# Expert stage of a fused block: rank levels for rare picks, and a new order of the stage's first passes

**Profile.** One profiled execution on the slowest core, in us unless ns is written; L12 is line 12 of the kernel. 1 busy time (PEld: TensorE's weight loads), 2 busy tenths in 40 slices (PEclk: granted clock), 3 DMA queues, 4 the chain that ended last, 5 costly groups with the idle time before them and its releaser, 6 DMA issues.

```text
span 1284.2 us, 25738 instructions
## 1 busy us (share of the span) xinstructions
PE 1118.9 (87%) x7606; PEld 684.8 (53%) x7607; DVE 954.1 (74%) x2388; ACT 554.8 (43%) x1211; POOL 497.8 (39%) x490
## 2 busy tenths in 40 slices
PE   6649999899899989989989989995279989998984
PEld 2215655566566556556556655654145555555552
DVE  6373785985986897797798698888757756666767
ACT  2515546546634635636535734551412223333321
POOL 0524234333342323324224323221299834444346
PEclk9869999899989989989989989986589989999997
DMA  9101010110101002002001001131534212322235
GB/s 369 47 0 42 1 33 18 35 51 18 34 18 52 26 10 68 18 18 69 18 18 58 28 18 51 36 108 59 172 110 126 76 27 43 47 49 43 39 94 180
DMA packets 62495, 74.79 MB, mean 58 GB/s; under 512 B 11188, under 2 KB 54844, under 8 KB 61636
## 3 DMA queue, kind: packets, MB, share of 16 engines
q1 hardware_dynamic: 55220, 63.64, 15.3%
q0 software_dynamic: 6144, 8.92, 4.2%
q10 hardware_dynamic: 1040, 1.05, 0.2%
HBM read 47.37 MB, written 26.49 MB: 58 GB/s over the span
## 4 chain that ended last, share of the span: by engine, by line
PE 46%; DVE 21%; issue 18%; POOL 8%; ACT 2%; DVEq 2%; DMA 2%; SPq 1%; POOLq 0%; ACTq 0%
PE bank L516 19%; PE bank L1025 7%; PE bank L897 4%; PE bank L1035 3%; PE bank L1059 3%; PE bank L880 2%; POOL arena L1461 1%; PE bank L858 1%; PE bank L889 1%; POOL consts L1453 1%; PE bank L753 1%; DVE arena L1992 1%; PE bank L772 1%; DVE mod L1958 1%; POOL arena L1464 1%
## 5 line engine op out<-in xcount | busy, mean ns | idle before, releaser
L516 PE MATMUL bank<-arena 128*128 128x512 f16 (+3 forms) x2592 | 526.1, 357 | 29.1 <-DVE arena L1854 18.2
L516 PEld LDWEIGHTS bank<-arena 128*128 128x128 f16 (+1 forms) x2592 | 245.8, 100 | 277.8 <-DVE arena L1854 19.1
L1025 PE MATMUL bank<-arena 128*128 x720 | 174.8, 386 | 19.6 <-issue 15.8
L1413 POOL TENSOR_TENSOR arena<-arena 128x512 f32<-128x512 f32 x31 | 39.4, 1271 | 334.6 <-DVE arena L1658 319.7
L1952 DVE SCALAR_TENSOR_TENSOR arena<-bank,gate_w,arena 128x256 f32 x240 | 104.6, 476 | 27.9 <-issue 24.9
L1025 PEld LDWEIGHTS bank<-arena 128*128 x720 | 68.6, 99 | 89.9 <-issue 27.6
L1035 PE MATMUL bank<-arena 128*128 x720 | 88.9, 274 | 1.8 <-issue 1.0
L1035 PEld LDWEIGHTS bank<-arena 128*128 128x128 f16 x720 | 70.2, 98 | 24.6 <-issue 4.8
L897 PE MATMUL bank<-arena 128*128 128x65 f32 x512 | 77.0, 313 | 0.0
L1347 ACT ACTIVATE arena<-bank 128x512 f32<-128x512 f32 x60 | 35.9, 598 | 90.1 <-PE bank L1025 90.1
L1188 ACT ACTIVATE arena<-arena 128x512 f32<-128x512 f32 x32 | 20.2, 632 | 123.9 <-DVE arena L1649 123.9
(11 more groups left out here) (269 smaller groups left out, 2099.2 us busy)
## 6 DMA issues: line engine op xcount, KB each, us to landing
arena<-in_ew SPq DMA_DIRECT2D x32, 384.0 KB, 3.0
arena<-in_x SPq DMA_DIRECT2D x10, 512.0 KB, 5.1
res_dram<-arena SPq DMA_DIRECT2D x9, 512.0 KB, 3.4
arena<-res_dram SPq DMA_DIRECT2D x32, 128.0 KB, 2.1
tok_dram<-arena SPq DMA_DIRECT2D x32, 128.0 KB, 1.9
tok_rows<-arena SPq DMA_DIRECT2D x32, 128.0 KB, 1.8
x_res<-arena SPq DMA_DIRECT2D x32, 128.0 KB, 1.8
arena<-x_res SPq DMA_DIRECT2D x8, 512.0 KB, 4.8
```

Source lines behind the costliest of these rows:

```text
L516: mm = eng.matmul(o, xa if w_moving else wa, wa if w_moving else xa, start=start and n == 1, stop=stop and n == last)
L1025: mm = pe.matmul(o, row_of(w[wi][:, :, at:at + EI]), tok_groups[:, bass.ds(g, 1), xi, k, :, :].rearrange("p g b n -> p (g b) n"), start=(n ...
L1413: nc.gpsimd.tensor_tensor(o, o, mh_g, ALU.mult).then_inc(out_chain, 1)
```

**Timings so far.**

| what | value |
| --- | --- |
| median of 3 runs | 1288.26 us (1286.17 to 1290.35) |
| the profiled execution's own time | 1285.98 us |
| its span in the profile | 1284.2 us |
| TensorE (PE) busy | 1118.9 us, 87% |
| VectorE (DVE) busy | 954.1 us, 74% |
| ScalarE (ACT) busy | 554.8 us, 43% |
| GpSimd (POOL) busy | 497.8 us, 39% |
| VectorE accumulation of the dense slots (L1952) | x240, mean 476 ns: 4 for each of 60 slots |
| VectorE gate by up (L1987) and low part (L1992) | x60 each, mean 687 and 868 ns |
| TensorE of the rare chunks: gate and up (L1059), down (L1067), turn (L1044) | 35.3, 15.7 and 12.9 us, 32 chunks |
| GpSimd issue of the indirect adds (L1493) and gathers (L1482) | x32 each, mean 1587 and 995 ns |

**Reference program.**

```python
h = _layernorm(x) * (1 + ca) + sa
x = x + ga * mixer(h)                      # recurrent mixer, 2 x 2048 tokens, D = 256
h = _layernorm(x) * (1 + cb) + sb
scores = softmax(h @ classifier.T)         # 40 experts: 32 with weights, 8 without
_, topk_idx = top_k(scores + bias, 6)
w = scores at topk_idx * 2.5
out = h * sum(w of the 8 experts without weights)
for e in 32 experts:                       # gate_up 256 -> 2 x 128, down 128 -> 256
    out += w[:, e] * (silu(h @ Wg[e].T) * (h @ Wu[e].T)) @ Wd[e].T
x = x + gb * out
```

**Change tried.**

- A pair is dense from 49 picks on. The rare picks of an expert are ranked in three levels of 16, and a chunk is made only for those levels of an expert that some group reaches; so there are 0 to 96 chunks, counted at run time.
- A mixed pass has two chunks beside each slot; there are as many mixed passes as chunks need. The rows of a chunk are turned one chunk ahead.
- The slots start without the lists of rare rows. Picking the rare rows (6 rounds of maxima and replacements for two halves, where there were 2) is spread over the slots of passes 0 and 1; a matrix product after pass 2 forms the lists. 6 passes run ahead of the mixed ones.
- Experts are split on GpSimd in the order 4 to 15, then, after `slots_ready` and four gathers, 24 to 31, 16 to 23. Items of experts 16 to 31 stand at slot 16 or later (`pad` empty slots if the others are fewer than 16), and wait for all splits.
- Constants of the index work are built in the mixer's last body; the first passes are unrolled in the code of TensorE and VectorE. A few fill-in jobs of the mixer move by one step.

```diff
-FILL = ([], ["q0", "q1"], ["q2", "q3", "k0", "k1"], ["k2", "k3", "gates", "dec"])
+FILL = ([], ["q0", "q1", "q2"], ["q3", "k0", "k1", "k2"], ["k3", "gates", "dec"])
+LEVELS = 3
+CHUNKS = LEVELS * E_R
-        ALONE, MIXED = 5, E_R // UNROLL
+        SCAN, AHEAD = 2, 6
+        SPLIT_FIRST = SCAN + 2
+        PER_PASS = 2 * UNROLL
+        ROUNDS = 2 * LEVELS // SCAN
+        SPLITS = ((1, 4, 0), (6, 8, -2), (4, 6, 2))
+        def split_by(e):
+            return (e | (((e & (E_R // 2)) >> 4) * (E_R // 2 - 1))) + (1 + RING)
 # TensorE
-            pe.wait_ge(slots_ready, 1)
-            run_slots(pe, dense)
+            def mixed(j, jr):
+                codes = load_items(pe, j * UNROLL + (LAG - 1), UNROLL + 1)
+                chunks = load_chunks(pe, jr)
+                for u in range(UNROLL):
...
+                    rare_gate_up(wr, jr, 2 * u)
+                    rare_turn(jr, 2 * u + 1)
+                    pe.wait_ge(mul_done, i + 1)
+                    gate_up(w, g, u, 0)
+                    rare_down(wr, jr, 2 * u)
...
+                    down(w_down_of, (u - 1) % 2, 0)
+                    wr = weights_of(chunks[2 * u + 1])
+                    rare_gate_up(wr, jr, 2 * u + 1)
+                    rare_turn(jr, 2 * u + 2)
+                    gate_up(w, g, u, 1)
+                    rare_down(wr, jr, 2 * u + 1)
+                    pe.wait_ge(acc_done, i * 2 + 2)
+                    down(w_down_of, (u - 1) % 2, 1)
+            for j in range(SCAN):
+                dense(j, split_first)
+            dense(SCAN, split_first)
+            pe.wait_ge(plan_set, 3)
+            for l in range(LEVELS):
+                mm = pe.matmul(bank[:, 7, 0:CHUNK_COLS], spread[:, l, :], chunk_hot[:, l, :], start=(l == 0), stop=(l == LEVELS - 1))
...
+            dense(SCAN + 1, split_first)
+            pe.wait_ge(slots_ready, 1)
+            n_whole, n_mixed = counts_of(pe)
+            for j in range(SPLIT_FIRST, AHEAD):
+                dense(j)
+            pe.wait_ge(weights_ready, E_R + RING)
+            rare_turn(0, 0)
+            with nc.Fori(0, n_mixed, engines=[pe.engine], hint_back_edge=True) as j:
+                mixed(AHEAD + j, j)
+            with nc.Fori(AHEAD + n_mixed, n_whole, engines=[pe.engine], hint_back_edge=True) as j:
+                dense(j, None)
 # GpSimd
-            pool.wait_ge(slots_ready, 1)
-            with pool.Fori(1, E_R // RING) as j:
-                split_experts(j)
+            for lo, hi, off in SPLITS:
+                if off < 0:
...
+                    pool.wait_ge(slots_ready, 1)
+                    for i in range(UNROLL):
+                        gather(0, i, i)
+                with pool.Fori(lo, hi) as j:
+                    split_experts(j, off)
...
+            with nc.Fori(0, n_mixed, engines=[pool.engine], hint_back_edge=True) as j:
+                for i in range(PER_PASS):
+                    pool.wait_ge(y_done, j * PER_PASS + (i + 2))
+                    pool.wait_ge(scattered, j * (PER_PASS * 16) + (i + 1) * 16)
+                    after_wait(UNROLL + 2 * i)
+                    nc.gpsimd.indirect_dma_start(x_res, bass.IndirectOffsetOnAxis(ap=moved_idx[i], axis=0),
+                                                 y_rare[i % UNROLL], None, compute_op=ALU.add).then_inc(scattered, 16)
+                    gather(j, i + UNROLL, UNROLL + 2 * i + 1)
 # VectorE
-            link(nc.vector.tensor_scalar(flags, bank[:, 0, 0:NS], RARE + 0.5, None, ALU.is_gt))
+            link(nc.vector.tensor_scalar(flags, bank[:, 0, 0:NS], LEVELS * RARE + 0.5, None, ALU.is_gt))
+            link(nc.vector.tensor_scalar(pad, bank[:, 3, 1:2], -1.0, float(SPLIT_FIRST * UNROLL), ALU.mult, ALU.add))
+            link(nc.vector.tensor_scalar(pad, pad, 0.0, None, ALU.max))
+            link(nc.vector.scalar_tensor_tensor(posn, late.broadcast_to([P, NS]), pad, posn, ALU.mult, ALU.add))
...
+            link(nc.vector.tensor_scalar(has_level, bank[:, 1, 0:LEVELS], 0.5, None, ALU.is_gt))
+            link(nc.vector.tensor_reduce(n_chunks, has_level, AX.X, ALU.add))
...
-            for r in range(RARE // 8):
-                of, to = (keys, left_keys) if r % 2 == 0 else (left_keys, keys)
-                for c in range(NS):
-                    ins = nc.vector.max(picks[:, c, r * 8:(r + 1) * 8], of[:, c, :])
...
-            dve.wait_ge(slots_ready, 1)
+            def extraction(j):
+                steps = [(k, what, c) for k in range(ROUNDS) for what in ("pick", "drop") for c in range(NS)]
...
+                    if what == "pick":
+                        nc.vector.max(of, keys[:, c, :]).then_inc(extracted, 1)
+                    else:
+                        nc.vector.match_replace(keys[:, c, :], of, keys[:, c, :], 0.0).then_inc(extracted, 1)
+                return run, len(steps) // UNROLL
...
+            for j in range(SCAN):
+                dense(j, extraction(j))
...
+            dense(SCAN)
+            dve.wait_ge(plan_filled, 3)
+            nc.vector.tensor_scalar(rare_list, bank[0:1, 6, 0:CHUNK_COLS], 0.0, None, ALU.add)
+            nc.vector.tensor_scalar(rare_idx, bank[:, 7, 0:CHUNK_COLS], own_row[:, 0:1], float(T), ALU.add, ALU.add).then_inc(slots_ready, 1)
+            dense(SCAN + 1)
```

More of the change, by code:

```diff
@@ L327, in adaln_kernel @@
         places = take(GT)
-        slot_row, slot_spare, slot_group = take(SLOTS), take(SLOTS), take(NS * QUADS)
-        half_of = take(NB)
+        slot_spare, slot_group = take(SLOTS), take(NS * QUADS)
+        half_of, sixteenth, own_expert, own_row = (take(NB) for _ in range(4))
+        assert place[0] <= RING * EW + E_R // 2 * (EW // 2) + 1024
         onehot = take(NS * MAX_ITEMS // 2, F16).rearrange("p (c n) -> p c n", c=NS)
-        ones32 = take(1)
-        flags, incl, posn, ones_c, seldom = (take(NS) for _ in range(5))
-        one16 = take(1, F16)
-        keys = take(NS * GT).rearrange("p (c n) -> p c n", c=NS)
-        left_keys = take(NS * GT).rearrange("p (c n) -> p c n", c=NS)
-        slots, slot_idx, slot_turned = (take(SLOTS) for _ in range(3))
-        last_item = take(NS)
-        assert place[0] <= RING * EW + E_R * EW // 2
+        flags, incl, posn, seldom, rarely = (take(NS) for _ in range(5))
+        most, n_chunks, n_first, before, pad = (take(1) for _ in range(5))
+        is_level, has_level, level_at = (take(LEVELS) for _ in range(3))
+        last_item = take(NS)
+        keys_at = place[0]
+        keys = take(NS * GT).rearrange("p (c n) -> p c n", c=NS)
+        ranks = take(LEVELS * SLOTS)
+        slot_rel = take(LEVELS * SLOTS)
+        CHUNK_COLS = CHUNKS + 16
+        chunk_hot = take(LEVELS * CHUNK_COLS).rearrange("p (l n) -> p l n", l=LEVELS)
+        index_end, place[0] = place[0], keys_at
+        spread = take(LEVELS * P).rearrange("p (l n) -> p l n", l=LEVELS)
+        place[0] = index_end
+        assert place[0] <= RING * EW + 3 * E_R // 4 * (EW // 2)
+        assert place[0] <= RING * EW + E_R * EW // 2
+        place[0] = x_in_at
+        same_expert, slot_row, in_quad, level_floor = take(P), take(SLOTS), take(QUADS), take(LEVELS)
+        ones32, ones_c, one16 = take(1), take(NS), take(1, F16)
+        in_quad0, expert0, early, late = (take(1) for _ in range(4))
+        assert x_in_at >= RING * EW + 3 * E_R // 4 * (EW // 2) and place[0] <= RING * EW + E_R * EW // 2
         place[0] = stage_end
@@ L346, in adaln_kernel @@
         LAG = 2
-        LIST = MAX_ITEMS + LAG + UNROLL + 2
+        rows_in = [take(ROW) for _ in range(UNROLL)]
+        LIST = MAX_ITEMS + LAG + UNROLL + 2 + 4 * UNROLL
         assert LIST % 4 == 0
-        ALONE, MIXED = 5, E_R // UNROLL
         REACH = LAG + UNROLL - 1
-        LEAST = (MIXED + 2) * UNROLL - REACH
+        SCAN, AHEAD = 2, 6
+        SPLIT_FIRST = SCAN + 2
+        PER_PASS = 2 * UNROLL
+        ROUNDS = 2 * LEVELS // SCAN
         items = mod[:, 0:2, :, :].rearrange("p i b d -> p (i b d)").bitcast(I32)
         passes_of = [items[0:1, LIST + i:LIST + i + 1] for i in range(2)]
-        rare_idx = items[:, 512:512 + E_R]
-        last_of = items[0:1, 560:560 + NG]
-        last_slot = mod[:, 1, 0, 64:64 + NG][0:1, :]
+        rare_idx = items[:, 512:512 + CHUNK_COLS]
+        last_of = items[0:1, 640:640 + NG]
+        last_slot = mod[:, 1, 0, 136:136 + NG][0:1, :]
+        rare_list = items[0:1, 656:656 + CHUNK_COLS]
+        moved_idx = [items[:, 776 + i:777 + i] for i in range(PER_PASS)]
         place[0] = 0
-        rows_in = [take(ROW) for _ in range(UNROLL)]
         y_rare = [take(D) for _ in range(UNROLL)]
@@ L573, in mixer_done, with counts_of @@
                 eng.wait_ge(tT_stored[r], NBLK // 2 * 16)
[L578 to L588, removed]
+        def counts_of(eng):
+            n_whole = eng.value_load(passes_of[0], min_val=(AHEAD + 1) * UNROLL, max_val=MAX_ITEMS + REACH + UNROLL) >> 2
+            return n_whole, eng.value_load(passes_of[1], min_val=PER_PASS, max_val=CHUNKS + PER_PASS - 1) >> 3
+        SPLITS = ((1, 4, 0), (6, 8, -2), (4, 6, 2))
```

(156 more changed lines are left out.)

205 lines of the change are left out of this document (113 added, 92 removed).

**Outcome.** The kernel now needs 3.9% less time.

The changed kernel takes 1237.22 us (median of 4 runs, 1235.36 to 1239.67) where the kernel before takes 1288.21 us: a ratio of 0.9605, with a 95% interval of 0.9582 to 0.9628, 51 us less. The span of its profiled execution is 1237.8 us, against 1284.2 us.

The account below looks back on a forecast made before the run. The prediction took TensorE to bound the expert stage from 937 to 1266 us. Terms 9 + 33 + 20 - 13 - 3 - 20 - 5 gave 21 us, or 33 with enough early experts; leaning to 30, it forecast 1258 us, 1216 to 1294.

Parts of the forecast that it names:

- Items that leave the dense set: Expert stage: a higher bound for dense pairs takes away 8 of 55 to 58 items, two passes of 16.6 us, saving 33 us.
- Fewer chunks: Mixed passes: chunks fall from 32 to perhaps 16 to 26, at about 2.1 us each, saving about 20 us.
- the adds to memory: Mixed passes: adds to memory at twice the former rate may hold them, costing 5 us.
- The earlier start: Start of the expert stage: slots no longer wait for the picking of rare rows, saving about 9 us.
- Picking inside the slots: Slots of the expert stage: 24 picking steps of about 0.7 us on an already loaded VectorE, costing 13 us.
- the lists: Expert stage: forming the lists of rare rows costs 3 us; they were expected near 995 us.
- The wait for the splits: Before the mixed passes: GpSimd's splits and gathers end near 1051 us, and TensorE's wait costs 20 us as the mean.
- the good case: Wait before the mixed passes: 8 us if passes 4 and 5 have early experts, against 40 us with late ones.

Follow-up runs that it names:

- both kernels with 60 slots: The kernel before with only the mixer's fill-in jobs moved, 1271.16 us, and the changed kernel with pairs dense from 17 picks on, 1302.88 us.

**Why the direction and the size came out, and which steps were wrong.**

The main cause of the 51 us is the smaller dense set: pairs with 17 to 48 picks left it, the slots fell from 60 to 44, and with the bound put back alone the changed kernel took 1302.88 instead of 1237.22 us, 65.7 us more. The second is not in the expert stage: the moved fill-in jobs of the mixer, alone in the kernel before, took off 19 us (14 to 25). Everything else together cost about 32 us (1302.88 us with the former bound, against 1271.16 us for the kernel before with the moved jobs). So the sum is -65.7 - 18.5 + 31.7 = -52.5 us. It closes by itself, as each term is a difference of two of the four times; against the 51 us it differs because the kernel before took 1289.66 us beside these runs and 1288.21 us beside the changed kernel. The forecast was 1258 us, with a range of 1216 to 1294 us. The direction came out by the forecast's largest term, fewer dense passes. That the time lies in the range is in part luck: a term of half the size, one of the wrong sign and one left out partly cancelled.

- Items that leave the dense set: the mechanism was right, the size half of what it was. Taken as 8 items and 33 us, since the trace before does not show how many pairs lie between 17 and 48 picks; it was 16 slots (at least 13 items) and 65.7 us. The price of a pass, 16.6 us, was right: 16.4 us. The changed kernel ran 11 passes, and its code allows no fewer beside 4 mixed ones; so a still smaller dense set would have taken nothing more off at this number of chunks. That is read from the code, and no run tried it.
- Fewer chunks, about 20 us: wrong in sign. The forecast had 16 to 26 chunks, because experts without a rare pick need none, and priced each by itself. The changed kernel ran 4 mixed passes of 8, so it had 25 to 32; even the 26 of the forecast would have needed 4 whole passes. With the former bound it also ran 4. There were as many chunk places as before, and each was dearer: over the dense passes they cost 70.0 us in 8 passes with one chunk a slot and 87.0 us in 4 passes with two (both kernels with 60 slots), 2.2 and 2.7 us a place. That took 17 us instead of giving 20.
- Why a chunk got dearer: the forecast set 5 us for the adds to memory. Without the adds the kernel took 1234.5 us in its one run, 2.7 us less, and a mixed pass still took 37.1 to 38.1 us. Between the two kernels with 60 slots, TensorE's waits for VectorE ahead of a chunk's products rose from 8.1 to 12.4 us, 4 of the 17 us. Its waits on "issue" rose from 7.8 us in 8 passes (about 1.1 us at a start) to 11.4 us in 4 (2.2 to 2.3 us at a start, and 2.3 us in short ones). The rest is not separated, and none of it was tried by taking it out.
- The earlier start, 9 us: about right. Between kernels with the same mixer the first dense product moved from 925.0 to 917.8 us, 7.2 us.
- Picking inside the slots, 13 us, and the lists, 3 us: too much. Passes 0 and 1 took 24.2 and 20.9 us, and 19.0 and 17.3 us in the kernel with the moved jobs alone, which does not pick there: about 9 us. All that the six passes ahead of the mixed ones cost more, the lists and the wait for the splits in it, was 10.4 us. Still the early start of the slots was given back in full: 7.2 us gained, 10.4 us lost until the mixed passes.
- The wait for the splits, counted as 20 us, 8 us in the good case: 5.07 us, and next to nothing by comparison, as the kernel with the moved jobs alone stood idle for 4.82 us at that place. The order of events was as forecast: GpSimd waited for the lists, but they were there at 983 us, not 995, and its last split ended at 1039.7 us, not 1051. It was the good case: passes 4 and 5 had early experts, and the one wait there that a split ended was of 1.09 us.
- The mixer: no term at all, and it was worth 19 us. The line that moved a few jobs was in the diff, and it was left uncosted. In the kernel before, TensorE waited 3.44 us for VectorE in a body, and the granted clock behind that wait was 0.51, that is 1.2 GHz. With the jobs moved the wait was 0.85 us, the clock 1.00, and the body 2.5 us shorter at the same 690 products. TensorE's waits in the body summed to the same (4.7 and 4.9 us); what fell was the time of the products, from 96.8 to 94.1 us.

The Trainium skill's page "TensorE: Matmul & The Clock Gate", section "Part 1: The HAM clock gate", says that the array's clock is let through at half rate when the engine has been idle and at full rate while it is busy. The trace agrees: 0.51 from 656.30 to 666.30 us, at the end of the wait of 3.44 us and behind it, and 1.00 at the wait of 0.85 us.

One loss is found but not explained. The first pass of the last dense loop, right behind the mixed ones, took 27.5 us in the changed kernel, from its first product to its last, and 24.2 us from start to start with the former bound, where the following passes took 16.4 us; in the kernel before, the pass at that place took 18.0 us. Between the two kernels with 60 slots the passes behind the mixed ones differ by 6.3 us for it, part of the 32 us above. TensorE's rows there, then one of VectorE (changed kernel):

```profile
1194.38 1.68 PE L1066 MATMUL bank<-arena 128*128 x7 [1.56 <-issue]
1198.10 2.10 PE L1066 MATMUL bank<-arena 128*128 x5 [2.03 <-issue]
...
1209.88 2.74 PE L1076 MATMUL bank<-arena 128*128 x12 [4.96 <-DVE arena L2129]
```

```profile
1206.23 0.88 DVE L2076 SCALAR_TENSOR_TENSOR arena<-bank,gate_w,arena 128x256 f32 x2 [5.23 <-issue]
```

So VectorE itself had stood idle for 5.23 us on "issue" before that. Whether the fetching of instructions, the loop's entry or the end of the indirect transfers caused it stays open; without the adds the pass had the same shape, with 4.79 us of "issue" on TensorE.

**What to carry to other kernels.**

Where a cheap and a dear path share a stage, the bound between them moves whole passes, and its worth is a count of the data times the price of a pass; get that count before you price anything finer, and look in the code for a least number of passes that caps it. Work that comes in whole passes is not saved by the piece: 25 chunks need as many passes as 32. Work that is spread into a loop is free only where the engine has room: VectorE had 3.46 us of work in a slot of 3.90 us, and what the earlier start gave was paid back there. A change of one line in a stage far from the main edit can be the second largest gain. In a stage that TensorE bounds, look at how its waits lie and not only at their sum: here the same 4.7 to 4.9 us of waits a body, in shorter pieces, left fewer slow products behind them. Compare a stage with the same stage of another kernel: the first passes and the waits ahead of the mixed ones were long in the kernel before too.

**What the runs showed of the hardware.**

VectorE's low-part step (two operands and the result in SBUF) took three times as long where it met GpSimd at work. Two instances in the changed kernel, the first while GpSimd splits experts, the second while GpSimd waits for the lists:

```profile
942.25 2.06 DVE L2129 TENSOR_TENSOR arena<-arena 128x512 f16<-128x512 f32 x1
...
958.38 0.68 DVE L2129 TENSOR_TENSOR arena<-arena 128x512 f16<-128x512 f32 x1
```

The steps around it that read PSUM or one operand kept their 0.67 us (L2124) and 0.67 us (L2110). The mean of this step was 1244 ns in the changed kernel's 28 plain slots and 696 ns in its 16 mixed ones (L2153); it was 868 ns over all 60 slots of the kernel before. The Trainium skill's page "SBUF — State Buffer", section "SBUF: two separate sides", says that VectorE and GpSimd share one pair of ports as an exclusive lock, which an operation of VectorE with two operands in SBUF takes against a GpSimd operation that reads SBUF. The trace agrees: 2.06 against 0.68 us.

TensorE's granted clock was 0.50 from 690.50 to 692.50 us behind a wait of 1.78 us for ScalarE, in the kernel with the moved jobs alone, and 1.00 behind a wait of 0.85 us in the same body, from 650.00 to 653.00 us.
